# A graph network's edge sort with its engines on different blocks, ranks offset by 8, and halved rank matmuls

### Which function is being tuned?

```python
h = jnp.maximum(_layernorm(x, axis=-1), 0.0)
x = x + jax.ops.segment_sum(h[src], dst, num_segments=6250)
h = jnp.maximum(_layernorm(x, axis=-1), 0.0)
# _L1_gnn_ref(h, ..., row=src, col=dst), 3 layers:
f1 = relu(x[row] @ nb_W[l] + nb_b[l])
f2 = relu(x[col] @ self_W[l] + self_b[l])
h = relu(jnp.concatenate([f1, f2], axis=1) @ att1_W[l] + att1_b[l])
log_alpha = (h @ att2_W[l] + att2_b[l])[:, 0]
mask = jnp.clip(sigmoid(log_alpha) * (ZETA - GAMMA) + GAMMA, 0.0, 1.0)
rowsum = segment_sum(mask, row, num_segments=n) + 1e-06
d_inv_sqrt = jnp.clip(rowsum ** (-0.5), 0.0, 10.0)
vals = mask * d_inv_sqrt[row] * d_inv_sqrt[col]
x = segment_sum(vals[:, None] * x[col], row, num_segments=n)
out = out + x
```

### What does the change do?

- The rank's identity matmuls go over 26 sums of two blocks each in place of 49 single blocks; VectorE makes those sums (`folded`). The last axis of the wide tiles grows from 50 to 52.
- Ranks and the numbers that they are compared with are offset by 8 (`RANK0`), so that an edge outside the window's block has a rank under 8. GpSimd's two tests for spills become one, on a small float copy of the ranks (`rank_few`) that ScalarE makes.
- GpSimd fetches the local keys in one subtraction, two rows ahead, from a table of bases; places are fetched in a step of their own.
- The stationary tile of the scatter has 128 columns (two halves of 64) in place of 100; the value tile is set to zero once, ahead of the loop. `block_wide` and `place_wide` have one buffer each, `hot` two.
- The engines stand at another row each: TensorE does `add_ranks(c)`, `count_sooner(c + 1)`, `scatter(c - 1)`; ScalarE `rank_wide(c)`, prefix `c + 1`, blocks `c + 2`, places `c + 1`, bins `c - 1`; VectorE picks ranks `c`, blocks `c + 1`, spreads `c - 1`, sets values `c`.

```diff
@@ -116,7 +117,8 @@
     k.CAP = cap
-    k.NBP = k.NB + 1
+    k.NBP = (k.NB // 4 + 1) * 4
+    k.HALF = P // 2
     assert k.NT >= WIN and k.NB < BLOCK_KEY
@@ -187,6 +192,9 @@
             nc.vector.tensor_copy(k.number[:, :], k.iota[:, :])
+            nc.vector.tensor_scalar(k.ranks[:, :], k.iota[:, :], float(RANK0), None, ALU.add)
+            nc.vector.tensor_scalar(k.bases[:, :], k.iota[:, 0:k.NB + 2], float(BLOCK_KEY), None, ALU.mult)
+            nc.vector.memset(k.rank0[:, :], float(RANK0))
             step = Chain(dve, s["step"])
@@ -296,7 +304,7 @@
-    NB, NBP = k.NB, k.NBP
+    NB, NBP, HALF = k.NB, k.NBP, k.HALF
     with ExitStack() as st:
         def sb(name, shape, dt):
@@ -304,66 +312,70 @@
         def ps(name, shape, dt=F32):
             return st.enter_context(nc.psum_tensor(name, shape, dt))
-        base = sb("base", [P, 1], F32)
-        key_w = sb("key_w", [P, WIN], F32)
         local = sb("local", [P, 2, WIN], BF16)
         place_w = sb("place_w", [P, 2, 2, WIN], BF16)
-        inside = sb("inside", [P, WIN], F32)
-        beyond = sb("beyond", [P, WIN], F32)
-        block_wide = sb("block_wide", [P, 2, WIN, NBP], BF16)
-        place_wide = sb("place_wide", [P, 2, WIN, NBP], BF16)
+        rank_few = sb("rank_few", [P, 2, WIN], F32)
+        off = sb("off_middle", [P, WIN], F32)
+        kept = sb("kept", [P, WIN], F32)
+        block_wide = sb("block_wide", [P, WIN, NBP], BF16)
+        place_wide = sb("place_wide", [P, WIN, NBP], BF16)
         rank_wide = sb("rank_wide", [P, 2, WIN, P], BF16)
-        hot = sb("hot_w", [P, COLS, GROUPS, NBP], BF16)
-        value = sb("value_w", [P, 2, WIN, 2 * NBP], BF16)
+        hot = sb("hot_w", [P, 2, COLS, GROUPS, NBP], BF16)
+        value = sb("value_w", [P, 2, WIN, 2 * HALF], BF16)
         twin = sb("twin", [P, 2, COLS - 1, WIN], BF16)
...
         picked = sb("picked_w", [P, COLS, GROUPS, NBP], BF16)
+        folded = sb("folded_w", [P, WIN, NBP // 2], BF16)
         spread = sb("spread", [P, WIN, P], BF16)
-        bins = sb("bins", [2 * NBP, 2, P], U8)
+        bins = sb("bins", [2 * HALF, 2, P], U8)
         sooner_ps = [ps(f"sooner_ps{i}", [P, GROUPS, NBP]) for i in range(2)]
         rank_ps = [ps(f"rank_ps{i}", [P, WIN]) for i in range(2)]
-        bins_ps = [ps(f"bins_ps{i}", [2 * NBP, P]) for i in range(2)]
-        by_column = [t[:, :, :, :].rearrange("p a g n -> p (a g) n") for t in (hot, picked)]
-        with phase(nc, "passed fetched blocks_wide places_wide hot_ready twins_ready values_ready prefixed prefix_ready picked "
-                       "ranked ranks_wide spread scattered bins_ready noted stored0 stored1 value_ready root_ready step "
-                       "pool_step") as (s, block):
+        bins_ps = [ps(f"bins_ps{i}", [2 * HALF, P]) for i in range(2)]
+        by_column = hot[:, :, :, :, :].rearrange("p b a g n -> p b (a g) n")
+        picked_cols = picked[:, :, :, :].rearrange("p a g n -> p (a g) n")
+        with phase(nc, "passed keyed placed blocks_wide places_wide hot_ready twins_ready values_ready prefixed prefix_ready "
+                       "picked folded ranked ranks_wide spread scattered bins_ready noted stored0 stored1 value_ready "
+                       "root_ready step pool_step") as (s, block):
             stored = [s["stored0"], s["stored1"]]
             @block.gpsimd
             def _(pool):
-                def fetch(c, b, step):
+                def fetch_key(c, b):
                     at = bass.ds(pool.value_load(k.starts[0:1, bass.ds(c, 1)]), WIN)
-                    step(pool.tensor_copy(key_w[:, :], k.key[:, at]))
-                    pool.tensor_copy(place_w[:, b, :, :], k.place1[:, :, at])
-                    step(pool.tensor_scalar(local[:, b, :], key_w[:, :], base[:, 0:1], None, ALU.subtract))
-                    step(pool.tensor_scalar(base[:, :], base[:, :], float(BLOCK_KEY), None, ALU.add))
-                    pool.sem_inc(s["fetched"], 1)
-                    step(pool.tensor_scalar(inside[:, :], local[:, b, :], -0.5 * (NB - 1), None, ALU.add))
-                    step(pool.tensor_tensor(inside[:, :], inside[:, :], inside[:, :], ALU.mult))
-                    step(pool.tensor_scalar(inside[:, :], inside[:, :], 0.25 * (NB - 1) ** 2, None, ALU.is_le))
-                    step(pool.tensor_tensor(k.spill[:, at], k.spill[:, at], inside[:, :], ALU.subtract))
+                    pool.tensor_tensor(local[:, b, :], k.key[:, at], k.bases[:, bass.ds(c, 1)].to_broadcast([P, WIN]),
+                                       ALU.subtract).then_inc(s["keyed"], 1)
+                def fetch_places(c, b):
+                    at = bass.ds(pool.value_load(k.starts[0:1, bass.ds(c, 1)]), WIN)
+                    pool.tensor_copy(place_w[:, b, :, :], k.place1[:, :, at]).then_inc(s["placed"], 1)
                 def note_spills(c, b, step):
...
                     at = bass.ds(pool.value_load(k.starts[0:1, bass.ds(c, 1)]), WIN)
-                    step(pool.tensor_scalar(beyond[:, :], rank_wide[:, b, :, 0], float(k.CAP), None, ALU.is_ge))
-                    step(pool.tensor_tensor(k.spill[:, at], k.spill[:, at], beyond[:, :], ALU.add))
+                    step(pool.tensor_scalar(off[:, :], rank_few[:, b, :], -(RANK0 + 0.5 * (k.CAP - 1)), None, ALU.add))
+                    step(pool.tensor_tensor(off[:, :], off[:, :], off[:, :], ALU.mult))
+                    step(pool.tensor_scalar(kept[:, :], off[:, :], 0.25 * (k.CAP - 1) ** 2, None, ALU.is_le))
+                    step(pool.tensor_tensor(k.spill[:, at], k.spill[:, at], kept[:, :], ALU.subtract))
                     pool.sem_inc(s["noted"], 1)
                 def row(c, b, nth, first):
...
                     step = Chain(pool, s["pool_step"])
+                    wait_count(pool, s, s["twins_ready"], c + 3)
+                    fetch_key(c + 2, b)
                     wait_count(pool, s, s["values_ready"], c + 2)
-                    fetch(c + 1, 1 - b, step)
+                    wait_count(pool, s, s["places_wide"], c + 2)
+                    fetch_places(c + 1, 1 - b)
                     if not first:
                         note_spills(c - 1, 1 - b, step)
-                pool.sem_inc(s["fetched"], 2)
+                pool.sem_inc(s["keyed"], 2)
+                pool.sem_inc(s["placed"], 2)
                 pool.sem_inc(s["noted"], 2)
-                step = Chain(pool, s["pool_step"])
-                step(pool.memset(base[:, :], 0.0))
-                fetch(0, 0, step)
+                fetch_key(0, 0)
+                fetch_key(1, 1)
+                fetch_places(0, 0)
                 each_row(pool, NB, row)
@@ -379,22 +391,22 @@
                     for a in range(COLS):
-                        nc.tensor.matmul(sooner_ps[b][:, :, :], k.later[:, :], hot[:, a, :, :],
+                        nc.tensor.matmul(sooner_ps[b][:, :, :], k.later[:, :], hot[:, b, a, :, :],
                                          start=a == 0, stop=False, skip_group_check=True)
...
                             last = nc.tensor.matmul(sooner_ps[b][:, by:GROUPS, :], k.onesb[:, :],
-                                                    hot[:, a, 0:GROUPS - by, :], start=False,
+                                                    hot[:, b, a, 0:GROUPS - by, :], start=False,
                                                     stop=a == COLS - 1 and by == GROUPS - 1, skip_group_check=True)
...
                 def add_ranks(c, b):
-                    pe.wait_ge(s["picked"], c + 3)
+                    pe.wait_ge(s["folded"], c + 3)
                     pe.wait_ge(s["twins_ready"], c + 3)
...
                     hold_waits(pe, s)
-                    for n in range(NB):
-                        nc.tensor.matmul(rank_ps[b][:, :], k.identb[:, :], by_column[1][:, :, n], start=n == 0, stop=False,
+                    for n in range(NBP // 2):
+                        nc.tensor.matmul(rank_ps[b][:, :], k.identb[:, :], folded[:, :, n], start=n == 0, stop=False,
                                          skip_group_check=True)
@@ -413,10 +425,11 @@
                 def row(c, b, nth, first):
-                    count_sooner(c, b)
                     add_ranks(c, b)
+                    count_sooner(c + 1, 1 - b)
                     if not first:
                         scatter(c - 1, 1 - b)
+                count_sooner(0, 0)
                 each_row(pe, NB, row)
@@ -425,14 +438,22 @@
                     act.sem_inc(s[name], 2)
-                def widen(c, b):
-                    act.wait_ge(s["fetched"], c + 3)
-                    act.wait_ge(s["hot_ready"], c + 1)
-                    nc.scalar.activation(block_wide[:, b, :, :], local[:, b, :].unsqueeze(2).to_broadcast([P, WIN, NBP]),
+                def widen_blocks(c, b):
+                    act.wait_ge(s["keyed"], c + 3)
+                    act.wait_ge(s["hot_ready"], c + 2)
+                    nc.scalar.activation(block_wide[:, :, :], local[:, b, :].unsqueeze(2).to_broadcast([P, WIN, NBP]),
```

(82 more changed lines are left out.)

### What did one profiled run look like?

The page is one execution under the profiler, slowest core; times in us unless marked ns, Lnnn a source line. Parts: engine busy times, 40 slices in busy tenths (PEclk is TensorE's granted clock), DMA queues, the critical chain, the costliest instruction groups (busy, mean ns, idle before and its releaser), DMA issues. The chain is left out here.

```text
span 4526.7 us, 258560 instructions
## 1 busy us (share of the span) xinstructions
PE 3923.0 (87%) x100368; PEld 3766.8 (83%) x100369; DVE 3699.7 (82%) x5871; ACT 1952.9 (43%) x4743; POOL 2522.8 (56%) x3439
## 2 busy tenths in 40 slices
PE   5888857888875999979997999979998899979997
PEld 5888857777774999968886999978887899979887
DVE  6666678988886888889996788889997788879998
ACT  4666636777762121135553111235554111125554
POOL 4555538978862222268885222248897222238987
PEclk7777769999997999989998999989999999989999
DMA  1000009999992777746662677746663677656665
GB/s 29 1 1 1 1 1 273 315 299 294 285 273 81 236 247 241 240 138 171 171 171 84 229 241 239 247 149 171 171 171 89 207 241 247 236 170 173 171 171 139
DMA packets 532058, 793.93 MB, mean 175 GB/s; under 512 B 66324, under 2 KB 466120, under 8 KB 531976
## 3 DMA queue, kind: packets, MB, share of 16 engines
q1 hardware_dynamic: 499048, 714.07, 49.5%
q0 software_dynamic: 32928, 78.72, 7.6%
HBM read 672.34 MB, written 120.24 MB: 175 GB/s over the span
## 5 line engine op out<-in xcount | busy, mean ns | idle before, releaser
L1330 POOL TENSOR_TENSOR message<-message 128x448 f32<-128x448 f32 x1029 | 1243.5, 1241 | 209.5 <-ACT message L1314 209.4
L1101 PE MATMUL pre_ps<-rows_a,hotT_a 128*128 128x64 bf16 x21609 | 1289.2, 193 | 52.1 <-DMA hotT_a<-hot_scratch 27.3
L1101 PE MATMUL pre_ps<-table,hotT_a 128*128 128x64 bf16 x21609 | 1288.7, 194 | 0.0
L1101 PEld LDWEIGHTS pre_ps<-rows_a,hotT_a 128*128 128x128 fp8e4 x21609 | 1131.3, 98 | 59.0 <-issue 58.8
L1101 PEld LDWEIGHTS pre_ps<-table,hotT_a 128*128 128x128 fp8e4 x21609 | 1131.8, 98 | 1.1 <-issue 1.0
L1341 DVE TENSOR_TENSOR message<-message 128x448 f32<-128x448 f32 x1029 | 994.2, 966 | 69.0 <-POOL message L1330 68.9
L1181 DVE SCALAR_TENSOR_TENSOR weighed<-pre_ps,w 128x448 f32<-128x448 f32 x1029 | 642.4, 624 | 309.5 <-PE pre_ps L1101 217.1
L1314 ACT ACTIVATE message<-high_ps,mask 128x64 f32<-128x64 f32 x3087 | 699.6, 326 | 298.4 <-PE high_ps L1273 279.2
L1285 PE MATMUL sum_ps<-message,hot_b 128*128 128x192 bf16 x7203 | 784.0, 247 | 7.4 <-DVE message L1341 5.7
L1273 PE MATMUL low_ps<-table,hot_b 128*128 128x64 bf16 x12348 | 528.7, 193 | 161.0 <-DMA hot_b<-hot_scratch 64.9
L1149 POOL TENSOR_SCALAR fresh<-gate 128x49 f32<-128x49 f32 x147 | 35.3, 240 | 1113.5 <-ACT gate L1129 1113.5
(11 more groups left out here) (149 smaller groups left out, 5130.0 us busy)
## 6 DMA issues: line engine op xcount, KB each, us to landing
hotT_a<-hot_scratch SPq DMA_DIRECT2D x1029, 224.0 KB, 4.6
hot_b<-hot_scratch SPq DMA_DIRECT2D x1029, 224.0 KB, 2.8
hot_scratch<-hot SPq DMA_DIRECT2D x343, 336.0 KB, 9.3
hot_a<-hot_scratch SPq DMA_DIRECT2D x147, 784.0 KB, 5.1
places<-slots_scratch POOLq DMA_DIRECT2D x686, 112.0 KB, 6.6
out<-res SPq DMA_DIRECT2D x1, 1536.0 KB
slots_scratch<-bins SPq DMA_DIRECT2D x49, 12.5 KB
raw<-in_src SPq DMA_DIRECT2D x1, 768.0 KB
```

The lines of the kernel that those rows point to most:

```text
L1101: last = nc.tensor.matmul(pre_ps[g][:, j, :], hotT[:, b, g, end, j * P:(j + 1) * P].bitcast(FP8), table, start=end + part == 0, stop=end = ...
L1330: pool.tensor_tensor(message[:, g, :, 1, :], message[:, g, :, 0, :], top[:, g, :, 0, :, 1], ALU.subtract).then_inc(s["rest_ready"], 1)
```

### How fast was the old version?

| | PE | DVE | ACT | POOL | granted clock |
|---|---|---|---|---|---|
| busy over the whole span, us | 3923.0 | 3699.7 | 1952.9 | 2522.8 | 0.935 |
| busy from 160 to 320 us, us | 137.01 | 107.74 | 105.00 | 90.68 | 0.79 |
| busy from 480 to 640 us, us | 131.41 | 108.84 | 99.95 | 83.08 | 0.77 |

### What was predicted before the run?

TensorE with short waits, in a ring of engines, was taken to pace the sort at 11.86 us a block; 10.3 us would gain 1.55 x 49 = 76 us, less about 5 for clearing: 71 us, so 4461 us, range 4425 to 4500.

### What happened to the run time?

The edit saved 2.3% of the run time.

The changed kernel took 4427.98 us, the median of 4 runs (4420.38 to 4435.54), against 4535.33 us of the kernel before on the same chip (4 runs, 4524.75 to 4542.38): ratio 0.9766, 95% interval 0.975 to 0.9781, so 107 us less. A "block" is one of the 49 destination blocks, one row of the sort's loop; `spread` is VectorE's comparison of the widened ranks with 128 numbers, from which the scatter is made, and it runs once a block.

A forecast was written before the change was run, and what follows sets the result against it.

The forecast's parts named there:

- the kernel would be faster: Whole kernel: faster by the change in the sort, chance 0.92; same 0.04, slower 0.04.
- the 23 matmuls taken away: Sort, TensorE: 23 of 49 rank matmuls go, at 72 ns each, 1.65 us a block.
- a ring over the engines: Sort before the change: TensorE, busy 10.0 us of an 11.86 us block, paces with short waits, engines waiting for each other.
- a block would take 10.3 us: Sort after the change: 10.3 us a block against 11.86, so 76 us gained over 49 blocks.
- Three terms: Sort's block: VectorE 9.1 us, some 9.5 with gaps; second ring 9.3; both near, with clock 0.79, giving 10.3 us.
- The ring over picked, ranks and rank_wide: Sort, second ring: picked, folded, ranks, rank_wide, prefix, picked again, 9.3 us a block with handovers.
- a load of 100 columns is slow: Sort's scatter: load 195 ns at 100 columns, 96 at 128, so its 3.6 us a block falls by 0.5.
- clearing the value tile costs 5 us: Value tile: clearing it once takes about 5 us off the 76 us gained.
- GpSimd might pace the blocks at 12.3 us: Sort, strongest opposing case: GpSimd's operations wait for VectorE, 12.3 us a block, time 4555 us; slower had chance 0.04.
- the stages behind the sort stay as they are: Stages behind the sort: no change, since the change acts in the sort alone.
- 71 were forecast: Sort's net gain: 76 us less about 5 us for clearing the value tile, 71 us.

### Why the time came out in the range

**That the kernel would be faster, by taking waits out of the sort: right.** The main cause of the 107 us is the new order of the work across the engines: with all else of the change in place and the old order alone put back, a block of the sort took 11.88 us, as before (11.86), and the kernel 0.9% more than before. With the new order it takes 8.95 us, with VectorE busy 158.4 of 160 us. VectorE's own work is 8.8 us a block under the old order and 8.9 under the new; what went is its waiting, 3.05 us a block. In the old order it stood for the scatter of the block before last to free its buffer, a scatter whose spread it had just made; in the kernel before that wait was 3.5 us a block. Which engine's part of the new order does most was not told apart, and neither was the worth of GpSimd's shorter work in the new order.

**That the 23 matmuls taken away are worth 1.65 us of a block: right as work, wrong as a gain by itself.** 49 rank matmuls took 3.52 us and 26 take 1.86. Without the new order they gained nothing, since the scatter then waited for VectorE's spread, which the fold delays. With it, putting the 49 matmuls back for the fold made a block 1.27 us longer (10.22 us), since TensorE then was busy 159.65 of 160 us.

**That TensorE with its short waits paced the sort before, in a ring over the engines: right.** Its 49 rank matmuls and its scatter both lay in that ring, and VectorE, idle for a third of the time, stood for the scatter in it.

**That a block would take 10.3 us: too high.** It took 8.95. Three terms were mis-sized. VectorE was put at 9.1 us of work and 9.5 with gaps; its instructions follow each other with hardly a gap, 158.4/160 x 8.95 = 8.9 us. The ring over picked, ranks and rank_wide was put at 9.3 us; of two blocks in a row it took 9.18 us in one, and 8.5 us in the next, and in the whole sort it held VectorE for 2.6 us. And 0.8 us was added for the two together and for a granted clock of 0.79. But the clock did not stay there: it was 0.88 in the same stretch. What ran at the clock's low level changed too. In the kernel before it was the scatter, on which VectorE waited: 4.06 and 3.42 us in turn, with records of 314 ns in the median. In the changed kernel the scatter takes 2.17 us, with records of 219 ns, and part of the count (the prefix matmuls) runs at 0.50 of full speed. Why the clock rose stays open: the kernel without the fold had TensorE always busy and a clock of 0.83.

**That a load of 100 columns is slow and 128 columns take 0.5 us off the scatter: the saving was wrong.** The 195 ns in the trace before was a mean over two clocks: its loads ran from 125 to 209 ns, and the 96 ns beside it, for 128 columns, came from the count, which ran at the high clock. In the new order, 104 columns load in 127 ns and 128 in 99, but the 36 matmuls take 2.19 and 2.17 us. With the old order and the low clock they took 3.74 us in the mean at 100 columns and 3.73 us at 128. So the width is hidden; that the scatter did fall, by 1.6 us, came from the clock. The Trainium skill, "TensorE: Matmul & The Clock Gate", section "Weight-path perf modes — Fast Weight Load (FWL) and DoubleRow", says that the fast load is on when the number of weights is 128, at about twice the speed. The trace agrees on the direction (127 against 99 ns), not on the factor.

**That clearing the value tile costs 5 us: nearly.** It took 3.90 us, and the first spread started 2.4 us later.

**That GpSimd might pace the blocks at 12.3 us: it did not.** Its operations do wait on VectorE's: one of 36 elements (`kept`) took 0.30 us at the least, and 2.49 us in a block where it ran beside VectorE's spread and ended 0.16 us after it. The Trainium skill, "SBUF — State Buffer", section "Who interferes with whom", says that the port pair shared by the two is an exclusive lock, and the trace agrees. But its work fits between, busy 92 to 104 of 160 us.

**That the stages behind the sort stay as they are: wrong.** The first hop went from 680.6 to 705.8 us, and on another chip from 657.4 to 683.9. It is bound by DMA (engines busy 95%), and the part that grew is its reads of the scratch table. With the wide tile kept and only the second end's rows moved from row 64 to row 52, the ratio to the kernel before fell from 0.976 to 0.968, the same as with 104 columns, 0.968. So the place of the rows loses 0.8% of the time, some 36 us; on one chip, with the scatter narrowed to 104 columns and the table padded, it was 32 us. Row 60 was as slow as row 64 (0.977), and declaring the scratch table behind the others gave about half of it back (0.972). The mechanism in memory stays open: the table's size, 24 more rows ahead of the later tables, and a distance of a multiple of 8192 bytes between the two ends are ruled out; the distance between the ends and their places in memory were not told apart. The Trainium skill, "DMA: Bandwidth & Descriptors", section "Latency and other measured facts", reports slow copies at row pitches of large powers of two; the pitch here is 6272 bytes in all cases, so it is no such case.

That the total was in the range is luck in part: two misses went opposite ways. The sort gained 137 us where 71 were forecast, and the first hop lost 25 us where nothing was. Had that stage kept its length, the time would have been about 4403 us, below the range.

### What carries over to other kernels?

Where an engine waits on a buffer that another frees, see how many of its own instructions lie between making the other's input and needing its result. Here putting other work in between took 2.9 us off a block, and only then did less work pay. Don't read a matmul's or a load's cost from a mean over a stage with a granted clock of 0.79: look at its least and its median, and at the clock of the stretch in which it ran. And a scratch table laid out anew for one stage is read by another: check the length of the stage that reads it.

### What was not expected of the hardware?

- Reads of the same bytes, in the same number of packets, from a table of under 1 MB in memory took more or less time by the rows at which they lie: the stage took 650.8 us with the second end at row 52 (and a scatter of 104 columns) and 683.9 us at row 64, on one chip. The reads took 323 and 355 us, the writes beside them 299 us in both.
- The same kernel took 4504 to 4537 us on different chips, and the profiles of two of them put it into that DMA-bound stage: 657.4 and 680.6 us, with the sort at 11.87 and 11.86 us a block.
- The half-speed level of TensorE's clock fell on the same work block after block: in the kernel before on the scatter (4.06 and 3.42 us in turn, the 30 matmuls of the count 2.12 us each time), in the changed kernel on the count (2.19 to 3.87 us for 30 matmuls, the scatter 2.17 us each time). The order of the work decides whether another engine waits on the slow part.
